# An expert adapter kernel: the first x in three transfers over two queues, with a shorter TensorE warm-up

## The chip, the cores and the metric

The kernel runs on one core of a Trainium2 chip. The metric is the device time of one execution in microseconds (us); lower is better. A core has five engines that run side by side and meet through semaphores: TensorE (PE, matrix products), VectorE (DVE), ScalarE (ACT), GpSimd (POOL) and SyncE (SP, which here only issues transfers). Transfers between memory and the on-chip buffers run on DMA engines. In this kernel SP and ACT issue them, each into a queue of its own.

## The reference

Four batches of 512 tokens with 512 features each. Each batch names one of three experts, and goes through that expert's adapter and layer norm:

```
Wd, bd, Wu, bu, g, b = the weights of expert stream[batch]
h = x @ Wd + bd              # 512 x 512 by 512 x 256
h = gelu(h)
h = x + h @ Wu + bu          # 512 x 256 by 256 x 512
mean, var over the 512 features
out = (h - mean) * rsqrt(var + 1e-5) * g + b
```

All data is float32.

## The kernel before

**Tiling.** x comes transposed, with the features on the 128 partitions in KT = 4 blocks k, and the 512 tokens S along the free dimension. Wd is 4 blocks k of 256 columns (two blocks j of 128), Wu is 2 blocks j of 512 columns. The down product fills `hid_ps` (two banks for each batch parity), the up product fills `y_ps` with one bank for each of four tiles of 128 tokens, t.

**Precision.** A float32 product on PE takes two passes. The kernel instead splits each operand in a high part (`x_hi`, `wd_hi`, `wu_hi`, `hid_hi`) and a remainder (`x_lo` and so on) and makes three faster products of them: high by high, low by high, high by low (lines L483, L487, L491 for down, L535, L537, L541 for up). An exception is block j = 0 of the first batch: `down_whole` (L443 to L448) multiplies the raw float32 blocks, so that it needs only the transfers and no splitting.

**Who computes what.** ACT makes `wd_hi` (L278, L316 for batch 0), `wu_hi` (L284), part of `x_hi` (L274), the residual with bias `x_res` (L292) and the gelu twice, once rounded into `hid_hi` (L298) and once in place (L300). DVE splits the first x blocks (`split_x`, L346 and L348), makes `hid_lo` (L354) and the layer norm: `tile_stats` L365, `centre` L382, `finish` L392. POOL makes the other remainders (`wd_lo` L242 and L220, `wu_lo` L225, `x_lo` L214) and the inverse roots (L230). PE also places the residual into `y_ps` by a transpose with the identity (L520).

**Order.** Every engine's order is written by hand, and an engine that waits holds everything behind it. ACT begins with the two DMA issues of the first x (features in halves of two blocks k each, semaphores `x_in[0][0]` and `x_in[0][1]`). SP first loads the expert index of batch 0 into a register, since the address of the weights depends on it. Then it issues Wd in two pieces (`first_wd_in[0]` for k = 0, 1 and `first_wd_in[1]` for k = 2, 3 and the biases), Wu, and the two halves of x of batch 1. Then it loads the other three indices into registers and goes on with Wd, Wu and the norm's rows of batch 1, x and the weights of batch 2, and so on, with no wait in between. The stores come last.

PE begins with `warm_up`: `WARM_UP_PRODUCTS` = 12 products of the identity with itself, whose result nobody reads. Then `down_whole(0)`, `down(0, 1)`, the residual, and `up` of batch 0. For later batches `down` of both blocks j, then for tiles 0 and 1 the `up` of j = 0 and of j = 1, then tiles 2 and 3. ACT's order in batch b puts `hi_x(b + 1, 0)` and `hi_wd(b + 1)`, which wait for transfers, ahead of `gelu(b, 0)` and `gelu(b, 1)`. DVE's order after the norm's first part of batch b is `finish` of tiles 0 and 1, `lo_hidden(b + 1, 0)`, `finish` of tiles 2 and 3, `lo_hidden(b + 1, 1)`.

The waits of `down_whole` stand in these lines:

```
for k in range(KT):
    if k % HALF == 0:
        pe.wait_ge(x_in[0][k // HALF], DMA)
        pe.wait_ge(first_wd_in[k // HALF], DMA)
    last = nc.tensor.matmul(hid_ps[:, 0, j, :], raw_wd(0, k, k + 1)[:, 0, j * P:(j + 1) * P],
                            x_raw[:, 0, k, :], start=(k == 0), stop=(k == KT - 1))
```

Of the kernel before, what the change touches and what calls it, by code (L numbers as in the profile page):

```python
# [10 lines left out]
P = 128  # L11
WARM_UP_PRODUCTS = 12
EPS = 1e-5
DMA = 16
# [3 lines left out]
def conditional_adapter_kernel(  # L18
# [5 lines left out]
    out: bass.AP,  # L24
):
    B, _, _, HALF, S = x_cols.shape
    KT = 2 * HALF
    H = KT * P
    BN = (weights.shape[2] - BIAS_PAD) // (2 * KT * P) * P
    JT = BN // P  # L30
    TT = S // P


    BIAS0 = KT * BN
    WD_END = BIAS0 + 8
# [8 lines left out]
    with ExitStack() as ctx:  # L44
# [3 lines left out]
        def sem(name):  # L48
            return ctx.enter_context(nc.semaphore(name))


        x_raw = sb("x_raw", [P, B, KT, S])
        w_raw = sb("w_raw", [P, B, WROW])
# [36 lines left out]

        x_in = [[sem(f"x_in{b}{c}") for c in range(2)] for b in range(B)]
        first_wd_in = [sem(f"first_wd_in{c}") for c in range(2)]
# [41 lines left out]
        y_done = sem("y_done")  # L134


        EARLY = KT + HALF
# [11 lines left out]
        block = ctx.enter_context(nc.Block())  # L149

        @block.sync
        def _(sp):
            expert = [sp.value_load(expert_of_batch[0:1, 0:1], min_val=0, max_val=weights.shape[0] - 1)]

            def row_of(b):
                return weights[bass.ds(expert[b], 1), :, :].rearrange("e q n -> (e q) n")

            def load_x(b, c):
                ks = slice(HALF * c, HALF * (c + 1))
                sp.dma_start(x_raw[:, b, ks, :], x_cols[b, c]).then_inc(x_in[b][c], DMA)  # L160

# [16 lines left out]

            sp.dma_start(w_raw[:, 0, 0:HALF * BN], row_of(0)[:, 0:HALF * BN]).then_inc(first_wd_in[0], DMA)
            sp.dma_start(w_raw[:, 0, HALF * BN:WD_END], row_of(0)[:, HALF * BN:WD_END]).then_inc(first_wd_in[1], DMA)  # L180
            load_wu(0)
# [86 lines left out]
        def _(act):  # L268
# [17 lines left out]
            def residual(b):  # L286
                act.wait_ge(wd_in[b], DMA)
                if b >= 2:
                    act.wait_ge(res_placed, TT * (b - 1))
                for k in range(KT):  # L290
                    act.wait_ge(x_in[b][k // HALF], DMA)
                    nc.scalar.activation(x_res[:, b % 2, k, :], x_raw[:, b, k, :], ACT.Identity,  # L292
                                         bias=bias_up(b, k)).then_inc(x_res_done, 1)
# [16 lines left out]

            for c in range(2):
                act.dma_start(x_raw[:, 0, HALF * c:HALF * (c + 1), :], x_cols[0, c]).then_inc(x_in[0][c], DMA)
            nc.scalar.preload_act_table(ACT.Gelu)
# [28 lines left out]
        def _(dve):  # L342
            def split_x(b, k):
                p, n = b % 2, KT * b + k + 1
                dve.wait_ge(x_in[b][k // HALF], DMA)
                nc.vector.tensor_copy(x_hi[:, p, k, :], x_raw[:, b, k, :]).then_inc(early_x_hi_done, 1)  # L346
                dve.wait_ge(early_x_hi_done, n)
                nc.vector.tensor_tensor(x_lo[:, p, k, :], x_raw[:, b, k, :], x_hi[:, p, k, :].bitcast(F32),  # L348
                                        ALU.subtract).then_inc(early_x_lo_done, 1)
# [87 lines left out]
        def _(pe):  # L437
# [5 lines left out]
            def down_whole(j):  # L443
                for k in range(KT):
                    if k % HALF == 0:
                        pe.wait_ge(x_in[0][k // HALF], DMA)
                        pe.wait_ge(first_wd_in[k // HALF], DMA)
                    last = nc.tensor.matmul(hid_ps[:, 0, j, :], raw_wd(0, k, k + 1)[:, 0, j * P:(j + 1) * P],  # L448
                                            x_raw[:, 0, k, :], start=(k == 0), stop=(k == KT - 1))
                last.then_inc(hid_ps_done, 1)  # L450
# [155 lines left out]
```

## Time and profile before

| | |
|---|---|
| time, median of 3 runs | 68.25 us (68.01 to 68.6) |
| time of the profiled execution | 67.71 us |
| its span (first to last instruction) | 65.8 us |
| PE busy | 57.7 us, 88% |
| DVE busy | 49.6 us, 75% |
| POOL busy | 40.3 us, 61% |
| ACT busy | 34.8 us, 53% |
| HBM read, written | 10.50 MB, 4.19 MB |

The profile is one execution of the program. The span begins with the first instruction and ends with the last; 1.9 us of the profiled execution's own time lie outside it. Busy shares are means over the whole span. The page's line on PE in 40 slices shows it busy from the second slice up to about 60 us, and the last 5 us belong to the norm of the last tiles and the stores. The page's mean granted clock of TensorE is 0.991 of full speed. Its rate of the DMA engines is 300 to 430 GB/s in most slices up to 34 us, with a gap in the slices around 12 us.

### The profile page before, as it was taken

The numbers are of one execution on the slowest core, as the hardware profiler recorded it, in microseconds if no ns is written. First come the engines' busy times: TensorE is split into PE (matmuls) and PEld (weight loads), VectorE is DVE, ScalarE is ACT, GpSimd is POOL, SyncE is SP. The second block draws the span as 40 slices with busy tenths as digits, with TensorE's granted clock in tenths as the row PEclk, the third lists the DMA queues.
The fourth block names the chain that finished last, engine by engine and source line by source line (L and its number), as shares of the span: only waits on it lengthen the run. The fifth ranks groups of instructions, "written<-read, shape, count | busy, mean of one in ns | idle before, by whom it ended". The sixth has DMA issues, their size and how long they took to land. (4 is left out here: it accounts for less than half of the span.)

```text
span 65.8 us, 975 instructions
## 1 busy us (share of the span) xinstructions
PE 57.7 (88%) x300; PEld 48.1 (73%) x300; DVE 49.6 (75%) x95; ACT 34.8 (53%) x51; POOL 40.3 (61%) x43
## 2 busy tenths in 40 slices
PE   0999999999999999999999999999999999990000
PEld 0999446898888888868888888888999898870000
DVE  0059912539999998969989894499999979999910
ACT  0700299987897559999940729991056204040000
POOL 4000070794999389999998999999199002327300
PEclk9999999999999999999999999999999999999996
DMA  0899897069999999999995074300000752400750
GB/s 0 319 329 309 309 351 289 10 173 420 274 354 416 423 411 339 414 415 411 413 426 217 17 306 179 157 10 0 0 0 0 319 214 105 159 0 0 258 194 26
DMA packets 4468, 14.75 MB, mean 224 GB/s; under 512 B 496, under 2 KB 496, under 8 KB 4464
## 3 DMA queue, kind: packets, MB, share of 16 engines
q1 hardware_dynamic: 4176, 13.65, 54.8%
q10 hardware_dynamic: 288, 1.05, 4.2%
q8 instruction: 2, 0.03, 0.2%
q14 instruction: 2, 0.02, 0.1%
HBM read 10.50 MB, written 4.19 MB: 223 GB/s over the span
## 5 line engine op out<-in xcount | busy, mean ns | idle before, releaser
L214 POOL TENSOR_TENSOR x_lo<-x_raw,x_hi 128x512 fp32r<-128x512 f32 x10 | 13.2, 1346 | 1.0 <-ACT x_hi L274 1.0
L535 PE MATMUL y_ps<-wu_hi,hid_hi 128*128 128x512 f32 x32 | 13.4, 418 | 0.0
L230 POOL TENSOR_TENSOR rstd<-var_eps,minus_half 128x2 f32<-128x2 f32 (+1 forms) x10 | 6.4, 639 | 10.5 <-DVE var_eps L373 10.5
L541 PE MATMUL y_ps<-wu_hi,hid_lo 128*128 128x512 f32 x32 | 12.7, 397 | 0.0
L537 PE MATMUL y_ps<-wu_lo,hid_hi 128*128 128x512 f32 x32 | 12.5, 392 | 0.0
L365 DVE BATCH_NORM_STATS2 stats<-y_ps 128x6 f32<-128x512 f32 x16 | 10.9, 691 | 2.1 <-PE y_ps L541 1.9
L225 POOL TENSOR_TENSOR wu_lo<-w_raw,wu_hi 128x512 fp32r<-128x512 f32 x8 | 10.4, 1321 | 2.1 <-ACT wu_hi L284 2.1
L382 DVE SCALAR_TENSOR_TENSOR y_ps<-y_ps,mean_var,ln_gb 128x512 f32<-128x512 f32 x16 | 11.5, 750 | 0.0
L392 DVE SCALAR_TENSOR_TENSOR result<-y_ps,rstd,ln_gb 128x512 f32<-128x512 f32 x15 | 10.8, 742 | 0.3
L292 ACT ACTIVATE x_res<-x_raw,w_raw 128x512 f32<-128x512 f32 x16 | 10.2, 711 | 0.0
L520 PE MATMUL y_ps<-ident,x_res 128*128 128x128 f32 x64 | 8.6, 272 | 0.0
L520 PEld LDWEIGHTS y_ps<-ident,x_res 128*128 128x128 f32 x64 | 7.6, 140 | 1.2
L483 PE MATMUL hid_ps<-x_hi,wd_hi 128*128 128x512 f32 x20 | 8.2, 410 | 0.0
L487 PE MATMUL hid_ps<-x_lo,wd_hi 128*128 128x512 f32 x20 | 7.8, 390 | 0.0
L491 PE MATMUL hid_ps<-x_hi,wd_lo 128*128 128x512 f32 x20 | 7.8, 390 | 0.0
L220 POOL TENSOR_TENSOR wd_lo<-w_raw,wd_hi 128x512 fp32r<-128x512 f32 x6 | 7.8, 1299 | 0.0
L346 DVE CAST x_hi<-x_raw 128x512 fp32r<-128x512 f32 x6 | 2.5, 422 | 6.7 <-DMA x_raw<-x_cols 6.6
L541 PEld LDWEIGHTS y_ps<-wu_hi,hid_lo 128*128 128x128 f32 x32 | 6.0, 187 | 1.6 <-DVE hid_lo L354 0.3
L537 PEld LDWEIGHTS y_ps<-wu_lo,hid_hi 128*128 128x128 f32 x32 | 6.1, 189 | 0.9
L535 PEld LDWEIGHTS y_ps<-wu_hi,hid_hi 128*128 128x128 f32 x32 | 6.0, 189 | 0.9
L441 PE MATMUL y_ps<-ident 128*128 128x128 f32 x24 | 5.3, 419 | 1.5 <-POOL ident L236 1.5
L298 ACT ACTIVATE hid_hi<-hid_ps,w_raw 128x512 fp32r<-128x512 f32 x6 | 4.1, 683 | 4.7 <-PE hid_ps L491 4.6
(35 smaller groups left out, 87.4 us busy)
## 6 DMA issues: line engine op xcount, KB each, us to landing
x_raw<-x_cols SPq DMA_DIRECT2D x6, 512.0 KB, 7.7
out<-result SPq DMA_DIRECT2D x6, 512.0 KB, 3.0
w_raw<-weights SPq DMA_DIRECT2D x4, 512.0 KB, 7.4
ln_gb<-ln_rows SPq DMA_DIRECT2D x4, 512.0 KB, 12.5
w_raw<-weights SPq DMA_DIRECT2D x3, 516.0 KB, 8.8
x_raw<-x_cols ACTq DMA_DIRECT2D x2, 512.0 KB, 4.1
out<-result SPq DMA_DIRECT2D x4, 256.0 KB, 2.4
w_raw<-weights SPq DMA_DIRECT2D x1, 260.0 KB, 3.6
```

The costliest lines, as they stand in the source:

```text
L214: nc.gpsimd.tensor_tensor(x_lo[:, b % 2, k, :], x_raw[:, b, k, :], x_hi[:, b % 2, k, :].bitcast(F32), ALU.subtract).then_inc(x_lo_done, 1)
L220: nc.gpsimd.tensor_tensor(wd_lo[:, p, k0:k1, :], raw_wd(b, k0, k1), wd_hi[:, p, k0:k1, :].bitcast(F32), ALU.subtract).then_inc(wd_lo_done, 1)
L225: nc.gpsimd.tensor_tensor(wu_lo[:, b % 2, j, :], raw_wu(b, j, j + 1)[:, 0, :], wu_hi[:, b % 2, j, :].bitcast(F32), ALU.subtract).then_inc( ...
L292: nc.scalar.activation(x_res[:, b % 2, k, :], x_raw[:, b, k, :], ACT.Identity, bias=bias_up(b, k)).then_inc(x_res_done, 1)
L365: nc.vector.bn_stats(stats[:, b % 2, t, :], y_ps[:, t, :]).then_inc(stats_done, 1)
L382: nc.vector.scalar_tensor_tensor(out=y_ps[:, t, :], in0=y_ps[:, t, :], scalar=mean_var[:, p, t, 0:1], in1=ln_gb[:, b, 0, :], op0=ALU.subtract,
L392: nc.vector.scalar_tensor_tensor(out=result[:, p, t, :], in0=y_ps[:, t, :], scalar=rstd[:, p, t:t + 1], in1=ln_gb[:, b, 1, :], op0=ALU.mul ...
L483: nc.tensor.matmul(hid_ps[:, p, j, :], wd_hi[:, p, k, cols], x_hi[:, p, k, :], start=(k == 0), stop=False)
L520: last = nc.tensor.matmul(y_ps[:, t, k * P:(k + 1) * P], x_res[:, b % 2, k, t * P:(t + 1) * P], ident[:], start=(k == 0), stop=False, is_t ...
L535: nc.tensor.matmul(y_ps[:, t, :], hid_hi[:, p, j, rows], wu_hi[:, p, j, :], start=False, stop=False, skip_group_check=True)
L537: nc.tensor.matmul(y_ps[:, t, :], hid_hi[:, p, j, rows], wu_lo[:, p, j, :], start=False, stop=False, skip_group_check=True)
L541: last = nc.tensor.matmul(y_ps[:, t, :], hid_lo[:, p, j, rows], wu_hi[:, p, j, :], start=False, stop=(j == JT - 1), skip_group_check=True)
```

## The change

The first x (1 MB) still lies in the same place on the chip. Its first half (k = 0, 1) is issued by ACT as before. Its second half is now two transfers of 256 KB: k = 2 behind the first half on ACT's queue, and k = 3 on SP's queue, between Wd's two pieces. Each has a semaphore of its own, and ACT, DVE and PE wait for the one of the block that they use. In memory that half of x of batch 0 lies block by block, so that each of the two transfers reads one contiguous stretch, in rows of 2 KB. The warm-up is 9 products instead of 12.

```
-WARM_UP_PRODUCTS = 12
+WARM_UP_PRODUCTS = 9
...
-        x_in = [[sem(f"x_in{b}{c}") for c in range(2)] for b in range(B)]
+        first_x_in = [sem(f"first_x_in{i}") for i in range(1 + HALF)]
+        x_in = [None] + [[sem(f"x_in{b}{c}") for c in range(2)] for b in range(1, B)]
...
+        def x_chunk_in(b, k):
+            return x_in[b][k // HALF] if b else first_x_in[max(0, k - HALF + 1)]
+
+        def first_chunk(k):
+
+            block = x_cols[0, 1].rearrange("q n -> (q n)").rearrange("(k q s) -> k q s", k=HALF, s=S)
+            return block[k - HALF]
...
             sp.dma_start(w_raw[:, 0, 0:HALF * BN], row_of(0)[:, 0:HALF * BN]).then_inc(first_wd_in[0], DMA)
+            sp.dma_start(x_raw[:, 0, KT - 1, :], first_chunk(KT - 1)).then_inc(first_x_in[HALF], DMA)
             sp.dma_start(w_raw[:, 0, HALF * BN:WD_END], row_of(0)[:, HALF * BN:WD_END]).then_inc(first_wd_in[1], DMA)
...
                 for k in range(KT):
-                    act.wait_ge(x_in[b][k // HALF], DMA)
+                    act.wait_ge(x_chunk_in(b, k), DMA)
...
-            for c in range(2):
-                act.dma_start(x_raw[:, 0, HALF * c:HALF * (c + 1), :], x_cols[0, c]).then_inc(x_in[0][c], DMA)
+            act.dma_start(x_raw[:, 0, 0:HALF, :],
+                          x_cols[0, 0].rearrange("q (k s) -> q k s", s=S)).then_inc(first_x_in[0], DMA)
+            act.dma_start(x_raw[:, 0, HALF, :], first_chunk(HALF)).then_inc(first_x_in[1], DMA)
...
                 p, n = b % 2, KT * b + k + 1
-                dve.wait_ge(x_in[b][k // HALF], DMA)
+                dve.wait_ge(x_chunk_in(b, k), DMA)
...
             def down_whole(j):
                 for k in range(KT):
+                    pe.wait_ge(x_chunk_in(0, k), DMA)
                     if k % HALF == 0:
-                        pe.wait_ge(x_in[0][k // HALF], DMA)
                         pe.wait_ge(first_wd_in[k // HALF], DMA)
```

On SP, at the start of the program, the kernel before has these instructions (two of Wd's pieces, 128x512 and 128x520, then Wu, then x of batch 1; the TENSOR_LOADs bring expert indices into registers):

```order
L153 TENSOR_LOAD expert_of_batch
L153 ISA x2
L179 ISA
L179 DMA w_raw<-weights 128x512
L180 ISA
L180 DMA w_raw<-weights 128x520
L166 ISA
L166 DMA w_raw<-weights 128x1024
L160 DMA x_raw<-x_cols 128x1024 x2
L184 TENSOR_LOAD expert_of_batch_ptr
```

The kernel after the change has these at the same place:

```order
L165 TENSOR_LOAD expert_of_batch
L165 ISA x2
L192 ISA
L192 DMA w_raw<-weights 128x512
L193 DMA x_raw<-x_cols 128x512
L194 ISA
L194 DMA w_raw<-weights 128x520
L179 ISA
L179 DMA w_raw<-weights 128x1024
L173 DMA x_raw<-x_cols 128x1024 x2
L198 TENSOR_LOAD expert_of_batch_ptr
```

One transfer of x is new behind Wd's first piece, and everything from Wd's second piece on, the register loads too, stands one issue later.

On PE, at the start, the kernel before has the warm-up (L441), the four products of `down_whole` (L448) and the first ones of `down(0, 1)`:

```order
L441 MATMUL y_ps<-ident 128x128 [waits ident_done]
L441 MATMUL y_ps<-ident 128x128 x11
L448 MATMUL hid_ps<-x_raw,w_raw 128x512 [waits first_wd_in0,x_in00]
L448 MATMUL hid_ps<-x_raw,w_raw 128x512
L448 MATMUL hid_ps<-x_raw,w_raw 128x512 [waits first_wd_in1,x_in01]
L448 MATMUL hid_ps<-x_raw,w_raw 128x512
L483 MATMUL hid_ps<-x_hi,wd_hi 128x512 [waits early_x_hi_done,first_wd_hi_done]
```

After the change the same place reads:

```order
L456 MATMUL y_ps<-ident 128x128 [waits ident_done]
L456 MATMUL y_ps<-ident 128x128 x8
L463 MATMUL hid_ps<-x_raw,w_raw 128x512 [waits first_wd_in0,first_x_in0]
L463 MATMUL hid_ps<-x_raw,w_raw 128x512 [waits first_x_in0]
L463 MATMUL hid_ps<-x_raw,w_raw 128x512 [waits first_wd_in1,first_x_in1]
L463 MATMUL hid_ps<-x_raw,w_raw 128x512 [waits first_x_in2]
L498 MATMUL hid_ps<-x_hi,wd_hi 128x512 [waits early_x_hi_done,first_wd_hi_done]
```

Three warm-up products are gone, and the fourth product of `down_whole` waits for a block of x of its own. Nothing else changes its place on PE.

## Rows read from the trace of the kernel before

**Rows 1.** The page: the span, and PE's busy time.

```profile
span 65.8 us, 975 instructions
PE 57.7 (88%) x300; PEld 48.1 (73%) x300; DVE 49.6 (75%) x95; ACT 34.8 (53%) x51; POOL 40.3 (61%) x43
```

**Rows 2.** Timeline of PE, 1 to 15 us: start, duration, engine, line, instruction, shapes, count.

```profile
1.53 5.32 PE L441 MATMUL y_ps<-ident 128*128 128x128 f32 x24 [1.53 <-POOL ident L236]
6.99 3.67 PE L448 MATMUL hid_ps<-x_raw,w_raw 128*128 128x512 f32 x8
10.10 0.80 PE L483 MATMUL hid_ps<-x_hi,wd_hi 128*128 128x512 f32 x1
...
10.97 0.39 PE L491 MATMUL hid_ps<-x_hi,wd_lo 128*128 128x512 f32 x1
...
13.25 1.91 PE L520 MATMUL y_ps<-ident,x_res 128*128 128x128 f32 x16
```

**Rows 3.** Timeline of SP's issues, 0 to 16 us.

```profile
3.55 0.40 SPq L179 DMA_DIRECT2D w_raw<-weights  x1
4.14 0.34 SPq L180 DMA_DIRECT2D w_raw<-weights  x1
...
5.04 0.98 SPq L160 DMA_DIRECT2D x_raw<-x_cols  x2
12.50 0.35 SPq L163 DMA_DIRECT2D w_raw<-weights  x1
...
15.03 0.34 SPq L163 DMA_DIRECT2D w_raw<-weights  x1
```

**Rows 4.** Transfers: queue, count, size of each, median us from issue to landing.

```profile
out<-result SPq DMA_DIRECT2D x4, 256.0 KB, 2.4
w_raw<-weights SPq DMA_DIRECT2D x1, 260.0 KB, 3.6
w_raw<-weights SPq DMA_DIRECT2D x1, 256.0 KB, 3.3
```

**Rows 5.** Timeline of DVE, ACT and POOL, 3 to 10 us.

```profile
3.93 0.43 DVE L346 CAST x_hi<-x_raw 128x512 fp32r<-128x512 f32 x1 [3.93 <-DMA x_raw<-x_cols]
...
7.86 0.63 ACT L316 ACTIVATE wd_hi<-w_raw 128x512 fp32r<-128x512 f32 x1 [4.93 <-DMA w_raw<-weights]
...
8.64 1.27 POOL L242 TENSOR_TENSOR wd_lo<-w_raw,wd_hi 128x512 fp32r<-128x512 f32 x1 [7.16 <-ACT wd_hi L316]
```

**Rows 6.** Timeline of ACT, 23 to 26 us.

```profile
23.84 1.06 ACT L278 ACTIVATE wd_hi<-w_raw 128x1024 fp32r<-128x1024 f32 x1 [1.51 <-DMA w_raw<-weights]
24.80 0.67 ACT L298 ACTIVATE hid_hi<-hid_ps,w_raw 128x512 fp32r<-128x512 f32 x1
25.37 0.65 ACT L300 ACTIVATE hid_ps<-hid_ps,w_raw 128x512 f32<-128x512 f32 x1
```

**Rows 7.** Timeline of DVE, 26 to 29 us.

```profile
26.06 0.69 DVE L354 TENSOR_TENSOR hid_lo<-hid_ps,hid_hi 128x512 fp32r<-128x512 f32 x1 [0.28 <-ACT hid_ps L300]
26.66 1.40 DVE L392 SCALAR_TENSOR_TENSOR result<-y_ps,rstd,ln_gb 128x512 f32<-128x512 f32 x2
27.98 0.68 DVE L354 TENSOR_TENSOR hid_lo<-hid_ps,hid_hi 128x512 fp32r<-128x512 f32 x1
```

**Rows 8.** Timeline of PE, 27 to 29 us.

```profile
27.26 0.39 PE L541 MATMUL y_ps<-wu_hi,hid_lo 128*128 128x512 f32 x1
...
28.17 0.39 PE L535 MATMUL y_ps<-wu_hi,hid_hi 128*128 128x512 f32 x1
28.40 0.39 PE L537 MATMUL y_ps<-wu_lo,hid_hi 128*128 128x512 f32 x1
28.71 0.50 PE L541 MATMUL y_ps<-wu_hi,hid_lo 128*128 128x512 f32 x1
29.05 0.40 PE L535 MATMUL y_ps<-wu_hi,hid_hi 128*128 128x512 f32 x1
```

**Rows 9.** Waits between 26 and 61 us: in total, times, longest.

```profile
PEld y_ps L541 <- DVE hid_lo L354: 0.3, 1, 0.3
```

**Rows 10.** Stretches: us, busy of each engine, granted clock, DMA share, GB/s.

```profile
4.25:5.25 1.00, 1.00 (x7) 1.00 (x6) 0.97 (x3) 0.00 (x0) 0.00 (x0) 1.00 0.80 234
...
11.25:13.25 2.00, 2.00 (x10) 1.59 (x9) 1.26 (x3) 1.75 (x3) 1.28 (x1) 1.00 0.04 16
```

More of the change, by code:

```diff
@@ L25, in conditional_adapter_kernel @@
 ):
-    B, _, _, HALF, S = x_cols.shape
+    B, _, _, N = x_cols.shape
+    HALF = 2
     KT = 2 * HALF
+    S = N // HALF
     H = KT * P
@@ L159, in load_x @@
                 ks = slice(HALF * c, HALF * (c + 1))
-                sp.dma_start(x_raw[:, b, ks, :], x_cols[b, c]).then_inc(x_in[b][c], DMA)
+                half = x_cols[b, c].rearrange("q (k s) -> q k s", s=S)
+                sp.dma_start(x_raw[:, b, ks, :], half).then_inc(x_in[b][c], DMA)
             def load_wd(b):
@@ L589 @@
     biases = np.concatenate([by_partition(L0_cond_b_down, jt), by_partition(L0_cond_b_up, kt)], axis=2)
+    halves = x.reshape(B, P, tt, 2, kt // 2, P).transpose(0, 3, 5, 4, 2, 1).reshape(B, 2, P, -1)
+    x_cols = np.ascontiguousarray(halves)
+    x_cols[0, 1] = halves[0, 1].reshape(P, kt // 2, S).transpose(1, 0, 2).reshape(P, -1)
     arrays = {
-        "x_cols": np.ascontiguousarray(
-            x.reshape(B, P, tt, 2, kt // 2, P).transpose(0, 3, 5, 4, 2, 1).reshape(B, 2, P, kt // 2, S)),
+        "x_cols": x_cols,
         "expert_of_batch": np.ascontiguousarray(np.asarray(itok_B_1_2).reshape(1, B)),
```

## The prediction

> **What bounds the kernel now.** I read the page first, then the timeline of each engine, then the waits of the later part. TensorE's matmul engine (PE) is busy for 57.7 us of a span of 65.8 [rows 1]. Before its first real product it runs 24 warm-up passes (12 products of two passes each) from 1.53 to 6.85, and the first product of the first batch starts at 6.99 [rows 2]. The warm-up is not what holds it: Wd's first piece is issued by SyncE (SP) at 3.55 [rows 3] and lands 3.3 us later [rows 4], at 6.85. Warm-up and weights end together, so both edits are needed to start earlier. From 6.99 on PE goes from one product to the next. If nothing else entered, every tenth that it starts earlier would be a tenth off the end.
>
> Something else does enter, at about 28 us. The last list of waits shows one stall of PE between 26 and 61 us, 0.3 us of a weight load that is held for `hid_lo` [rows 9]. It belongs to the `up` product L541 at 28.71. Products start 0.23 apart (28.17, 28.40), but this one comes 0.31 after its predecessor and the next another 0.34 later [rows 8], so the matmuls lose 0.19 of those 0.3. I follow it back. The `hid_lo` it needs is written by VectorE (DVE) from 27.98 to 28.66, in a row of work that runs without a pause from 26.06: one `hid_lo`, two `finish` (L392), one `hid_lo` [rows 7]. The operation at 26.06 had itself waited 0.28 us for ScalarE (ACT) to end the second gelu of batch 1, which ran from 25.37 to 26.02; the gelus stand behind `hi_wd(2)`, which had waited 1.51 us for Wd of batch 2 and started when that landed, just before 23.84 [rows 6]. That transfer was issued at 15.03, in the series that SP starts at 12.50 [rows 3]. SP had issued both x pieces of batch 1 by 6.02 and then spent 6.5 us reading three expert indices into registers, while the DMA engines ran dry: 16 GB/s from 11.25 to 13.25 [rows 3, 10].
>
> So there are two chains to the product at 28.71: PE's own, with 0.19 us of slack there, and the one that starts in SP's register loads and goes through Wd of batch 2, ACT and DVE. The second arrives last. PE is dense after it, and what follows is carried along with it.
>
> **The change, part by part.**
>
> Wd's first piece. Ahead of it on the shared DMA engines stood 1024 KB of x; now it is 768 KB. In the trace the first x piece was used at 3.93 [rows 5]; from there the second x piece and Wd's first piece, 768 KB, took until 6.85, which is 0.97 us for each 256 KB. One such block fewer gives 5.88. From the other side, the shortest landing of any 256 KB transfer is 2.4 us (the last stores) [rows 4], which from 3.55 gives 5.95. I take 5.95, and with the 0.11 us between landing and first weight load seen before, PE's first product at about 6.05, 0.9 us earlier.
>
> Warm-up. 23 steps from 1.53 to the last pass's end at 6.85 are about 0.22 us a pass; six passes fewer end it at 5.55. It is 0.5 us short of the new start, so it doesn't hold the product. The pitch also shows its clock. These passes of 128 columns step at twice the pitch of the transposes of the same size (16 in 1.91 us, 0.12 each), and the 8 passes of L448 at 512 columns take 3.67 us, 0.43 each [rows 2]. So the warm-up ran at 1.2 GHz and the products at 2.4. I count on the same rise in spite of the pause.
>
> Wd's second piece and the two x blocks. k = 2 of `down_whole` waits for Wd's second piece. It was issued at 4.14 and landed 3.6 us later, at 7.74 [rows 3, 4]. The bytes up to and with it are the same in both kernels, so I leave it at 7.74. SP has one more issue ahead of it (about 0.5, the spacing of its x issues: two in 0.98), which puts it at 4.6, more than 3 us before the landing, hidden. But on the DMA side there is a risk: ACT's queue now ends about a microsecond sooner, while SP's first packets can't come sooner than before. The rate already dips to 234 GB/s from 4.25 to 5.25 [rows 10], against the 300 to 350 around it. At worst 0.3 us is lost. PE would ask for k = 2 at 6.05 + 4 x 0.43 = 7.77, just when it lands, and k = 3 of x, between the two Wd pieces, is there sooner. So `down_whole` ends 0.75 to 0.85 us sooner.
>
> Next on PE, L491 started at 10.97 and would start at 10.2. It needs `wd_lo`, which GpSimd (POOL) ends at 9.91, after ACT's `wd_hi` at 7.86, which follows the landing of Wd's second piece [rows 5]. That fits with 0.2 us to spare. PE's gain behind `down` is 0.75 us. It is 0.45 if Wd's second piece is the 0.3 late.
>
> What becomes of it. ACT's `wd_hi`, residual, `wu_hi` and first gelu are tied to that second piece and don't move. PE reaches batch 1's `up` 0.75 us sooner. There it first meets `hid_lo` of j = 0, done at 26.75 [rows 7]. L541 of 27.26 would now be due at 26.5, with its weight load 0.23 ahead of it, and comes about 0.5 late [rows 8]. Then it meets `hid_lo` of j = 1, done at 28.66 as before: the loss of 0.19 grows to about 0.45 and L541 starts at 28.71 again. DVE's idle 0.28 grows likewise, since its start at 26.06 hangs on the gelu. The sum at the profiled execution: 0.75 behind `down`, less 0.75 given back in two waits for `hid_lo`, is 0 (the 0.5 and the growth of 0.26 from 0.19 to 0.45), and the span stays 65.8, its time 67.71. The timed runs have a median 0.54 above that (68.25). Where a run is late because PE's clock rises late, PE's chain is the later one and part of the gain counts; the slack of 0.19 beside runs from 68.01 to 68.6 suggests a tenth or two on the median. I say 68.15.
>
> The Trainium skill (DMA: Bandwidth & Descriptors, "Issuing engines are not separate DMA queues") says that the queues of ACT and SP end on the same 16 engines and interleave, so that spreading transfers over them buys only issue time. The trace agrees as far as it goes, since total bytes set the landings above. By that rule alone the change could move only the order of landings, the sum would be 0 for Wd's second piece, and so it is here.
>
> **The rivals.**
>
> B, the gain comes through. If in most runs PE's own chain is the later one at 28.7 (a Wd of batch 2 that lands 0.6 us sooner than in the profile would do: 0.75 less the 0.19), 0.75 comes off: 67.5; halfway, 67.85. For it: the margin between the chains is only 0.19, and the median run is slower than the profiled one. Against: nothing in the change makes that transfer sooner, and the profiled run shows the other order. I give 0.12 to the whole and 0.10 to a part.
>
> C, the clock stays low (the one that ends slower). Between warm-up's end near 5.55 and the first product near 6.05 PE now pauses for 0.5 us, where before it paused 0.1. The rise came about 5.0 us after the first pass, at the warm-up's very end. It decides from a rise later than about 8.2 on: PE at the lower clock from 6.05 to then has lost 1.1, which uses up the 0.9 of its earlier start and the slack. If the rise comes as long after 6.05 as it came after 1.53, it comes at 11.05; until then passes take 0.86 instead of 0.43, so 5.8 of the 8 are done, and the rest end near 12.0, where before it was 10.10. That is 1.9 late, less the slack of 0.19: 1.7 us, 69.95. Each microsecond that the rise comes sooner takes 0.5 off, so a rise at 9.3 gives 69.1. For it: the margin was small. Against: the pause is short beside the stretches of work before and behind it. Chance 0.13.
>
> D, SP's later series. The register loads begin 0.5 us later (one more issue ahead). If they take their 6.5 us whatever is in the queues, the whole series, Wd of batch 2, the gelu and L541 come 0.5 us later: 68.7. For it: the one earlier read, of one index, had SP issuing at 3.55, so a read alone is long. Against: 6.5 us is more than twice that, and it ends about when the queues run dry, so it looks as if it waited for them; then a later begin is absorbed. Chance 0.15.
>
> The skill (Runtime: NRT & Kernel Launch, "The launch sequence") calls such a load a round trip to HBM of some 1.3 us. By it the loads would not wait for the queues at all and D would hold; the 6.5 us here speaks for waiting, but no row shows what for.
>
> **How the numbers follow.** Forecast A, the gain is absorbed: 0.50, 68.0 to 68.4. B 0.22, C 0.13, D 0.15. A difference of 1% (0.68 us) is about what a measurement of this kernel can tell. Faster by more: the whole of B and a little of its part, 0.15. Slower by more: C and a sliver of D, 0.15. Within: 0.70. The range goes from the whole of B, 67.45, to D with a tenth or two on top, 68.9; it leaves out C.
>
> **What would show it.** Right: first L448 near 6.05, Wd's second piece near 7.74, L491 near 10.2, but ACT's L278 of batch 2 still near 23.84, and PE losing some 0.9 us at L541 of batch 1 for `hid_lo`. Step by step wrong: first L448 after 6.4 (the transfer price); L448 passes at 0.86 (C); SP's issue at 12.50 moved to 13.0 (D), or moved forward, with L278 before 23.5 (B). A span that is shorter while L278 hasn't moved would refute the chain through Wd of batch 2.

## The result, and the profile after

The changed kernel takes 68.77 us (median of 20 runs, 67.97 to 69.68), the kernel before beside it 68.22 (20 runs): a ratio of 1.0098, 95% interval 1.0061 to 1.0135. It is slower by about 0.55 us, where the forecast was 68.15, no change. 68.77 lies inside the range given. Some executions of either kernel are over 1.5% slower than its fastest, and the ratios, here and below, leave those out while the medians count all, so the two need not agree.

Two executions of the changed kernel were profiled. The first took 69.4 us, more than its median, the second (named `after_b`) 68.1, less than its median. I show both, because their starts differ, and rest the account on what both show. Lines have moved: L463 is the old L448 (`down_whole`), L498 the old L483, L556 the old L541 (`up` with `hid_lo`), L361 and L363 the old L346 and L348 (`split_x`), L369 the old L354 (`hid_lo`), L331 the old L316 (`wd_hi` of the second piece), L292 the old L278.

The page of the first: span and busy time of the engines, beside [rows 1].

```profile
span 67.2 us, 964 instructions
PE 58.5 (87%) x294; PEld 47.7 (71%) x294; DVE 51.2 (76%) x95; ACT 34.6 (52%) x51; POOL 40.5 (60%) x43
```

Its timeline on PE (start, duration, engine, line, instruction, count, idle time before and what ended it), against [rows 2]:

```profile
1.54 4.21 PE L456 MATMUL y_ps<-ident 128*128 128x128 f32 x18 [1.54 <-POOL ident L250]
6.30 5.73 PE L463 MATMUL hid_ps<-x_raw,w_raw 128*128 128x512 f32 x8 [0.55 <-DMA w_raw<-weights]
11.46 0.79 PE L498 MATMUL hid_ps<-x_hi,wd_hi 128*128 128x512 f32 x1
...
34.63 0.40 PE L498 MATMUL hid_ps<-x_hi,wd_hi 128*128 128x512 f32 x1
...
60.22 0.40 PE L556 MATMUL y_ps<-wu_hi,hid_lo 128*128 128x512 f32 x1
```

The same engine in `after_b`:

```profile
core 0 of [0], span 65.9 us
...
6.22 1.96 PE L463 MATMUL hid_ps<-x_raw,w_raw 128*128 128x512 f32 x4 [0.80 <-DMA w_raw<-weights]
8.70 1.96 PE L463 MATMUL hid_ps<-x_raw,w_raw 128*128 128x512 f32 x4 [0.52 <-DMA w_raw<-weights]
10.09 0.80 PE L498 MATMUL hid_ps<-x_hi,wd_hi 128*128 128x512 f32 x1
...
58.92 0.40 PE L556 MATMUL y_ps<-wu_hi,hid_lo 128*128 128x512 f32 x1
```

And products of the kernel before that the rows ahead of the prediction don't hold, the first of batch 2 and the last two of `up`:

```profile
33.39 0.39 PE L483 MATMUL hid_ps<-x_hi,wd_hi 128*128 128x512 f32 x1
...
58.74 0.39 PE L537 MATMUL y_ps<-wu_lo,hid_hi 128*128 128x512 f32 x1
58.97 0.40 PE L541 MATMUL y_ps<-wu_hi,hid_lo 128*128 128x512 f32 x1
```

The first product starts at 6.30 and 6.22 instead of 6.99. None of it is left at 10.1: in `after_b` PE waits a second time, 0.52 us, in the middle of the same group, for Wd's second piece, and L498 starts at 10.09 where L483 had started at 10.10 [rows 2]. In the first execution the 8 passes took 5.73 us instead of 3.67, and L498 came at 11.46: the first five passes stood 0.85 to 0.98 apart, as at the lower clock, and the last two 0.43. (The profile's column of the granted clock reads 1.00 there all the same, so it is the step between passes that shows it.)

Now the end. In `after_b` the last product starts 0.05 earlier than in the kernel before, yet the execution took 68.1 us against 67.71. From the start of the last `up` product to the end of the execution it is 68.1 - 58.92 = 9.18 us, and 69.4 - 60.22 = 9.18 in the other profile of the changed kernel. Before, it was 67.71 - 58.97 = 8.74. The comparison at the end of the next section finds one of these two lengths, within 0.06 us, in every profile of the study.

SP's issues and the use of what they bring, first execution of the changed kernel, against [rows 3, 5, 6, 7]:

```profile
3.45 0.40 SPq L192 DMA_DIRECT2D w_raw<-weights  x1
3.90 0.54 SPq L193 DMA_DIRECT2D x_raw<-x_cols  x1
4.63 0.34 SPq L194 DMA_DIRECT2D w_raw<-weights  x1
...
5.53 0.91 SPq L173 DMA_DIRECT2D x_raw<-x_cols  x2
12.86 0.35 SPq L176 DMA_DIRECT2D w_raw<-weights  x1
...
8.24 0.63 ACT L331 ACTIVATE wd_hi<-w_raw 128x512 fp32r<-128x512 f32 x1 [5.31 <-DMA w_raw<-weights]
...
24.46 1.06 ACT L292 ACTIVATE wd_hi<-w_raw 128x1024 fp32r<-128x1024 f32 x1 [1.47 <-DMA w_raw<-weights]
...
12.80 1.48 DVE L361 CAST x_hi<-x_raw 128x512 fp32r<-128x512 f32 x1 [4.34 <-DMA x_raw<-x_cols]
14.31 1.66 DVE L363 TENSOR_TENSOR x_lo<-x_raw,x_hi 128x512 fp32r<-128x512 f32 x1
...
29.11 0.68 DVE L369 TENSOR_TENSOR hid_lo<-hid_ps,hid_hi 128x512 fp32r<-128x512 f32 x1
```

Wd's second piece is used at 8.24 (8.65 in `after_b`) instead of 7.86. SP's later series starts at 12.86 instead of 12.50. The first x of batch 1 reaches DVE at 12.80 (11.66 in `after_b`), where in the kernel before it was 11.17:

```profile
11.17 0.43 DVE L346 CAST x_hi<-x_raw 128x512 fp32r<-128x512 f32 x1 [2.71 <-DMA x_raw<-x_cols]
11.63 0.69 DVE L348 TENSOR_TENSOR x_lo<-x_raw,x_hi 128x512 fp32r<-128x512 f32 x1
```

The windows of 4.25 to 5.25 us, last two columns the DMA share and GB/s, of the changed kernel and then of `before_w9`, which has the old transfers (the profiled execution of the kernel before: 0.80 and 234, [rows 10]):

```profile
4.25:5.25 1.00, 1.00 (x7) 1.00 (x6) 0.96 (x3) 0.00 (x0) 0.00 (x0) 1.00 0.61 150
```

```profile
4.25:5.25 1.00, 1.00 (x7) 1.00 (x6) 0.97 (x3) 0.00 (x0) 0.00 (x0) 1.00 0.97 377
```

With 256 KB less in ACT's queue, the DMA engines ran 150 GB/s in this microsecond (162 in `after_b`). That is the hole the prediction named as a risk. Whether it is what holds up Wd's second piece is taken up below, with `k3_last_w12`.

### The profile page after: what moved, and what is told of

The parts are those of the page before. It is cut to its first block and busy times, and to the rows that moved or that the text cites. A ratio compares the mean times of both kernels' runs of the same rounds, so it can differ in the third digit from the quotient of the medians.

```text
span 67.2 us, 964 instructions
## 1 busy us (share of the span) xinstructions
PE 58.5 (87%) x294; PEld 47.7 (71%) x294; DVE 51.2 (76%) x95; ACT 34.6 (52%) x51; POOL 40.5 (60%) x43
## 5 line engine op out<-in xcount | busy, mean ns | idle before, releaser
L556 PE MATMUL y_ps<-wu_hi,hid_lo 128*128 128x512 f32 x32 | 12.6, 394 | 0.0
L244 POOL TENSOR_TENSOR rstd<-var_eps,minus_half 128x2 f32<-128x2 f32 (+1 forms) x10 | 6.4, 640 | 10.2 <-DVE var_eps L388 10.1
L361 DVE CAST x_hi<-x_raw 128x512 fp32r<-128x512 f32 x6 | 3.6, 596 | 8.5 <-DMA x_raw<-x_cols 8.5
L498 PE MATMUL hid_ps<-x_hi,wd_hi 128*128 128x512 f32 x20 | 8.2, 411 | 0.0
L556 PEld LDWEIGHTS y_ps<-wu_hi,hid_lo 128*128 128x128 f32 x32 | 6.0, 187 | 1.4
L363 DVE TENSOR_TENSOR x_lo<-x_raw,x_hi 128x512 fp32r<-128x512 f32 x6 | 6.1, 1017 | 0.2
```

The costliest lines, as they stand in the source:

```text
L498: nc.tensor.matmul(hid_ps[:, p, j, :], wd_hi[:, p, k, cols], x_hi[:, p, k, :], start=(k == 0), stop=False)
L556: last = nc.tensor.matmul(y_ps[:, t, :], hid_lo[:, p, j, rows], wu_hi[:, p, j, :], start=False, stop=(j == JT - 1), skip_group_check=True)
```

## The experiments

The theories, at first: A, the earlier products are absorbed; C, the warm-up of 9 leaves the clock low; D, SP's register loads, and all behind them, come one issue later. Later ones: Wd's second piece is late; the x of batch 1 is late and meets a busy DVE. Each kernel was timed beside the kernel before on the same chip, in 5 rounds.

**The warm-up alone.**

```
-WARM_UP_PRODUCTS = 12
+WARM_UP_PRODUCTS = 9        # in the kernel before: before_w9
```

> The kernel before with 9 warm-up products and its transfers as they were. Wd's first piece still lands near 6.85, so PE pauses from about 5.55 to 6.99. Theory of the pause (a pause between warm-up and first product postpones the rise of PE's clock): most or all of the 8 passes of the first products at 0.86 us instead of 0.43, L483 starts near 12 to 13 instead of 10.10, time 69.2 to 70.5, ratio 1.015 to 1.03. Theory of the transfers (the slowdown comes from the new order of the transfers, and the warm-up length is harmless): 68.2, ratio 1.00.

68.08 us beside 68.04, ratio 0.9985 (0.9932 to 1.0038). Its PE timeline, and its waits for `hid_lo` up to 36 us:

```profile
6.21 3.67 PE L448 MATMUL hid_ps<-x_raw,w_raw 128*128 128x512 f32 x8 [0.46 <-DMA w_raw<-weights]
```

```profile
PEld y_ps L541 <- DVE hid_lo L354: 0.8, 2, 0.4
```

Two things follow. With the old transfers the first product starts at 6.21, so Wd's first piece lands there as early as it does with the new ones (2.6 us behind its issue, against 2.7 and 2.6 in the two profiles of the changed kernel and 3.3 in the one of the kernel before); what PE started 0.78 sooner was given back, batch 2's first product being at 33.58 against 33.39 (A). And after a pause of 0.46 us the passes ran at 0.43 us each.

**The warm-up in the changed kernel**: 12, 11 and 10 products instead of 9.

> The changed transfers with the old 12 warm-up products. The warm-up ends at 6.85 and the first product follows at once, though Wd's first piece is there by 6.2. Theory of the pause: no pause, so the passes run at 0.43 again, time 68.0 to 68.4, ratio 0.997 to 1.003. Theory of the transfers: SP's later series (12.86 instead of 12.50) alone makes it slower by 0.36, 68.6, ratio 1.005 or more.

> The changed transfers with 11 warm-up products. The warm-up ends near 6.4, behind the landing of Wd's first piece near 6.2, so there is no pause and PE starts 0.45 earlier than before. Theory of the pause together with the absorbed gain: 68.0 to 68.3, ratio 0.997 to 1.002. If the gain at PE's start comes through: 67.8, ratio 0.993. Theory of the transfers: 68.6.

> The changed transfers with 10 warm-up products. The warm-up ends near 6.0 and leaves a pause of 0.2 to 0.3 before the product near 6.25. Theory of the pause: between the kernel with 11 and the one with 9, nearer the latter if any pause postpones the rise: 68.4 to 68.8. Theory of the transfers: 68.6, the same as with 9, 11 or 12.

Beside 68.04 us they take 68.67, 68.79 and 69.06, ratios 1.0126 (1.0064 to 1.0189), 1.0137 (1.0083 to 1.0191) and 1.0165 (1.0088 to 1.0242). With 9 it was 68.77. There is no gain in more warm-up: the medians' 1% isn't the clock. The timeline of PE and ACT in `after_w12`:

```profile
6.30 1.96 PE L463 MATMUL hid_ps<-x_raw,w_raw 128*128 128x512 f32 x4
9.37 1.95 PE L463 MATMUL hid_ps<-x_raw,w_raw 128*128 128x512 f32 x4 [1.11 <-DMA w_raw<-weights]
```

```profile
9.32 0.63 ACT L331 ACTIVATE wd_hi<-w_raw 128x512 fp32r<-128x512 f32 x1 [6.39 <-DMA w_raw<-weights]
```

Wd's second piece is used at 9.32, 1.46 us later than in the kernel before, and PE waits 1.11 us for it.

**One more issue on SP, nothing else** (in the kernel before: the second half of x of batch 1 in two transfers, ahead of the register loads; what waits for it counts both).

```
-            load_x(1, 1)
+            for k in range(HALF, KT):
+                sp.dma_start(x_raw[:, 1, k, :], x_cols[1, 1][:, k - HALF, :]).then_inc(x_in[1][1], DMA)
```

> The kernel before with one more issue on SP ahead of the three register loads: the second half of x of batch 1 in two transfers of 256 KB, same bytes, same order. Theory of the later series (the register loads take their time whatever is queued, so one issue more moves all of SP's later transfers): SP's L163 at 12.9 instead of 12.5, everything behind Wd of batch 2 0.4 to 0.5 later, 68.45, ratio 1.006. Theory of Wd's second piece (the slowdown comes from that piece landing late): it isn't touched here, 68.05, ratio 1.000.

> The kernel before with one more issue ahead of SP's register loads (x of batch 1, second half, in two transfers), once more. If the later register loads are the whole cause: within 0.15 of after_b. If the changed transfers cost something besides (Wd's second piece and x of batch 1 landing later): 0.2 or more below after_b, ratio 1.003 to 1.006 against 1.009 to 1.013.

The second is the same kernel again, beside the changed kernel again, on one chip:

> The changed kernel once more, as it is, on the same chip and in the same rounds as the kernel before with one more issue. Both theories expect ratio 1.006 to 1.013, about 0.55 above the kernel before.

68.56 us beside 68.13 (1.0060, 1.0024 to 1.0096), and 68.56 beside 68.25 (1.0035, 0.9992 to 1.0078). There the changed kernel takes 68.79 (1.0065, 1.0020 to 1.0109). So one more issue on SP, with the first x and the warm-up as they were, costs 0.43 and 0.31 us of the change's 0.55 and 0.54. When I saw this I read it as D. The place of the cost is shown below, and it is another one.

**The third block of x moved** (changed kernel, 12 warm-up products): on ACT's queue behind the other x, which takes the issue off SP; or on SP behind Wd's second piece instead of ahead of it.

```
-            sp.dma_start(x_raw[:, 0, KT - 1, :], first_chunk(KT - 1)).then_inc(first_x_in[HALF], DMA)
             sp.dma_start(w_raw[:, 0, HALF * BN:WD_END], row_of(0)[:, HALF * BN:WD_END]).then_inc(first_wd_in[1], DMA)
+            sp.dma_start(x_raw[:, 0, KT - 1, :], first_chunk(KT - 1)).then_inc(first_x_in[HALF], DMA)
```

> The first x in three transfers, but all on ACT's queue, with 12 warm-up products: SP's order is that of the kernel before. Both theories (the later series; Wd's second piece late) have their cause on SP's queue, so both expect 68.0 to 68.2, ratio 0.998 to 1.003, Wd's second piece by 6.8 to 7.8 and SP's series at 12.5. If the split itself cost something (rows of 2 KB, three semaphores), it would stay near 68.6.

> The changed kernel with 12 warm-up products and the block k = 3 issued behind Wd's second piece instead of ahead of it. SP has the same number of issues ahead of the register loads as in the changed kernel. Theory of the later series alone: no difference to the changed transfers with 12 products, 68.6, ratio 1.010. Theory of Wd's second piece alone: that piece lands by 7.0, PE does not wait in the middle of the first products, 68.05 to 68.2, ratio 1.000 to 1.002. Both: 68.4.

On ACT's queue: 68.47 beside 68.13, ratio 0.9963 (0.9913 to 1.0013); its runs fall in two groups, 67.4 to 67.9 and 68.4 to 68.9, so this one is inconclusive. Behind Wd's second piece: 69.17, 1.0148 (1.0083 to 1.0212). There Wd's second piece is back at 7.12 and PE is early again (L498 at 9.36), and then stops for `hid_lo` (timeline of ACT, waits up to 36 us):

```profile
7.12 0.63 ACT L331 ACTIVATE wd_hi<-w_raw 128x512 fp32r<-128x512 f32 x1 [4.20 <-DMA w_raw<-weights]
```

```profile
PEld y_ps L556 <- DVE hid_lo L369: 1.4, 2, 1.0
```

Repairing the wait that is seen at the start brought no time back, and in the profile the next wait is the one for DVE (A again).

The window of 4.25 to 5.25 us in the same execution:

```profile
4.25:5.25 1.00, 1.00 (x6) 1.00 (x6) 0.96 (x3) 0.00 (x0) 0.00 (x0) 1.00 0.64 182
```

The hole is there, nearly as in `after_w12` (147 GB/s), and still Wd's second piece is used 2.2 us earlier than there. What is late instead is the block k = 3, whose landing took 4.3 us from its issue at 4.50. So in these two profiles the order on SP's queue decides which of the two comes late; that the hole is why one of them must is not shown.

**The register loads moved to the start** (in the kernel before: all four indices are loaded first, and without the bounds checks on them, so that nothing stops SP later; the same in the changed kernel).

```
-            expert = [sp.value_load(expert_of_batch[0:1, 0:1], min_val=0, max_val=weights.shape[0] - 1)]
+            _, expert = nc.values_load_multi_w_load_instructions(
+                expert_of_batch[0:1, 0:B], engines=(mybir.EngineType.SP,), min_val=0, max_val=weights.shape[0] - 1,
+                skip_runtime_bounds_check_because="the inputs hold 1 or 2")
...
-            _, others = nc.values_load_multi_w_load_instructions(
-                expert_of_batch[0:1, 1:B], engines=(mybir.EngineType.SP,), min_val=0, max_val=weights.shape[0] - 1)
```

> The kernel before with all four expert indices loaded at the start, in one pair of loads, and their bounds checks left out, so that SP's series has no stop. Wd of batch 2 then is issued near 9 instead of 15.03 and lands several us sooner; the DMA engines have no gap near 12 us. Theory of two chains (PE's own, and the one through SP's loads and Wd of batch 2, within 0.2 us of each other): only the 0.2 of PE's stall and DVE's waits is to be had, and the first product stays near 6.2 to 6.9, so 67.7 to 68.0, ratio 0.995 to 0.999. If the series sets the end in the timed runs by more than the profile shows: 67.0 to 67.5.

> The changed kernel (9 warm-up products) with all four expert indices loaded at the start without bounds checks, so that no register load stands behind the extra issue. Compare with load4 (67.57 beside a kernel before of 68.13). Theory that the later series is the whole cause: the same as load4, ratio 0.992. Theory of VectorE's chain: x of batch 1 still lands at 12 or later behind k = 3 on SP's queue, so most of the loss to load4 stays, ratio 0.999 to 1.006.

> load4 once more (the kernel before with all four indices loaded at the start, no bounds checks), now on the same chip and in the same rounds as the changed transfers with that edit. Both theories expect about 67.5, ratio 0.991 to 0.995.

> The changed kernel with all four indices loaded at the start, beside load4_b. If the register loads' later start was what the change cost, and its first products are otherwise worth nothing, it equals load4_b within 0.2. If the new order of the first transfers helps once the loads are gone: 0.3 less than load4_b, 67.2, ratio 0.985 to 0.989. If the late x of batch 1 is a cost of its own: 0.3 or more above load4_b, 67.8.

`load4`: 67.57 beside 68.13 (0.9990, 0.9943 to 1.0036), again 67.88 beside 68.02 (1.0003, 0.9969 to 1.0037). The change with it: 67.27 beside 68.28 (0.9833, 0.9779 to 0.9887) in one series of runs, and 67.98 beside 68.02 (0.9952, 0.9906 to 0.9997) in a second one. SP's series now starts at 5.97 instead of 12.50 (timeline of `load4`):

```profile
4.89 0.90 SPq L163 DMA_DIRECT2D x_raw<-x_cols  x2
5.97 0.34 SPq L166 DMA_DIRECT2D w_raw<-weights  x1
```

On the kernel before this brings nothing that two measurements confirm, so the series of 12.50 isn't what sets its time. On the changed kernel it takes the cost away: beside `load4_b`, in the same rounds, the difference is 0.10 us.

**The x of batch 1** (its two transfers exchanged; its first block ahead of Wu, with the loads at the start; its first half and the gelu ahead of Wu's work in the changed kernel; and in the kernel before, DVE's split of it put behind both `hid_lo`).

```
-            load_x(1, 0)
             load_x(1, 1)
+            load_x(1, 0)         # x11_first
...
             load_x1(0)           # load4_x1k0: 256 KB, ahead of load_wu(0)
...
-            load_wu(0)
             load_x(1, 0)
+            load_wu(0)           # after_x10_first; gelu(0, 0) ahead of hi_wu(0) on ACT
...
-            split_x(1, 0)
             lo_hidden(0, 0)
             lo_hidden(0, 1)
+            split_x(1, 0)        # split_later
```

> The kernel before with the two halves of x of batch 1 issued in the other order, so that the half which VectorE splits first (k = 0) comes 512 KB later. SP's issues are as many as before, and the first x, Wd and Wu aren't touched. Theory of VectorE's chain (VectorE takes x of batch 1 ahead of its first hid_lo and then works with almost no pause until the second hid_lo of batch 1, which sets the end): L346 of batch 1 starts near 12.4 instead of 11.2 to 11.5, meets GpSimd's wu_lo and runs at 1.0 to 1.5 instead of 0.43, the end comes 0.7 to 1.3 later, ratio 1.010 to 1.018. Theory of SP's later series and theory of Wd's second piece: nothing moves, 68.1, ratio 1.00.

> The kernel before with VectorE's two operations on x of batch 1, k = 0 (L346, L348), behind the two hid_lo of batch 0 instead of ahead of them. Theory of VectorE's chain: they ran in an idle stretch and now lengthen the dense one by 1.1 to 2.3, the end comes 0.7 to 2.0 later, ratio 1.010 to 1.030. Theory of the chain through Wd of batch 2 and ACT alone: VectorE had 0.28 of slack there and PE 0.19, a cost of at most 0.8 to 1.9 only if VectorE is dense; if VectorE has pauses that take it up, 68.1, ratio 1.00.

> load4 (the kernel before with all indices loaded at the start) with the first block (k = 0, 256 KB) of x of batch 1 issued ahead of Wu, and the second block behind it. Theory of VectorE's chain: the block lands near 8.5 to 9, VectorE splits it in 1.1 us before GpSimd's wu_lo begins, and its chain up to the second hid_lo of batch 1 starts earlier, 0.3 to 0.8 less than load4: 66.9 to 67.3, ratio 0.983 to 0.989. Theory of Wd of batch 2 alone: as load4, 67.6, ratio 0.992; Wu later by 0.75 could cost as much.

> The changed kernel with all indices loaded at the start and with x of batch 1, k = 0, issued ahead of Wu. Theory of VectorE's chain: L346's cast of that block starts near 10 instead of 12 and stays clear of GpSimd's wu_lo, second cast of batch 1 by 14.5 to 15.0, 66.7 to 67.1, ratio 0.978 to 0.984, as load4_x1k0 or a little better. If the earliest products don't matter: the same as load4_x1k0, 67.06.

> The changed kernel (register loads where they were) with the first half of x of batch 1 issued ahead of Wu, the number of issues unchanged, and ScalarE's first gelu ahead of wu_hi, since Wu comes later. Theory that x of batch 1 landing late costs: that half lands near 11.2 instead of 12.2 to 12.9, VectorE's second cast of batch 1 starts 0.5 to 1 sooner, 68.0 to 68.4 where the changed kernel has 68.77 (ratio 0.998 to 1.003). Theory of SP's later series alone: nothing gained, ratio 1.007 to 1.012; a Wu that is late for the first up product would show as a wait of PE for wu_lo.

`x11_first`: 68.40 beside 68.28 (1.0080, 1.0031 to 1.0129). `split_later`: 69.19 (1.0133, 1.0076 to 1.0191), and PE waits for the `finish` behind it. `load4_x1k0`: 67.06 (0.9834, 0.9772 to 0.9896), but with the change, in a later series, `after_load4_x1k0`, 67.99 beside 68.02 (0.9985, 0.9944 to 1.0026). `after_x10_first`: 69.08 beside 68.02 (1.0095, 1.0051 to 1.0138). Timeline of DVE in `x11_first`, then waits of PE in `split_later`:

```profile
13.23 1.39 DVE L346 CAST x_hi<-x_raw 128x512 fp32r<-128x512 f32 x1 [4.84 <-DMA x_raw<-x_cols]
```

```profile
PE y_ps L520 <- DVE result L392: 1.5, 1, 1.5
```

A split done later costs 0.9 us, and a late first x of batch 1 between 0.1 (medians) and 0.5 (ratio): DVE has no pause from its second cast of batch 1 to the second `hid_lo` of batch 1, 12.0 us in the changed kernel (17.09 to 29.11), and every `hid_lo` and `finish` behind it moves along. But bringing that x forward in the changed kernel didn't repair it. No version was faster than both kernels in two series of runs: the two that gained over 1%, `after_load4` and `load4_x1k0`, have six runs each of one series, and `after_load4` didn't repeat it.

**All profiles together.** Eighteen experiments and the two given kernels leave 20 profiles. For each I took the start of the last `up` product from the timeline of PE, and subtracted it from that execution's own time. Between the first product of batch 2 and that last one there are 25.55 to 25.60 us in every profile, and from it to the issue of the last store 3.74 to 3.77. The rest, from the last product to the end of the execution, falls on two lengths with nothing between. Part of it lies inside the span and part outside; the outside part can be read in every timed run, since each has its time and its span, and the means are given.

| kernels | SP's instructions | last `up` product to end, us | of it inside the span | outside it, mean of all runs | SP: last branch to the next instruction | from that to SP's last |
|---|---|---|---|---|---|---|
| before, before_w9, x11_first, split_later, k3_on_act_w12 | 80 | 8.73 to 8.79 | 6.81 to 6.82 | 1.93 to 1.95 | 0.14 | 0.44 |
| load4 and load4_b, load4_x1k0, after_load4 and _b, after_load4_x1k0 | 69 to 71 | 8.74 to 8.79 | 6.54 to 6.58 | 2.18 to 2.22 | 0.16 | 0.15 |
| the changed kernel (twice), w10, w11, w12, k3_last_w12, after_x10_first, before_issue6 (twice) | 81 | 9.13 to 9.18 | 6.95 to 6.98 | 2.18 to 2.20 | 0.47 | 0.22 |

The last two columns are from SP's own records in the trace, where after the wait for the last store there is a branch, then a DRAIN instruction, and a semaphore instruction as the last. Between `before` and `before_issue6` no other engine's number of instructions differs. Three of the rows from which the column of ends comes, in `before_issue6_b` (own time 68.72), `k3_on_act_w12` (68.86) and `after_load4_b` (67.95), timeline of PE:

```profile
59.54 0.40 PE L542 MATMUL y_ps<-wu_hi,hid_lo 128*128 128x512 f32 x1
```

```profile
60.13 0.40 PE L556 MATMUL y_ps<-wu_hi,hid_lo 128*128 128x512 f32 x1
```

```profile
59.19 0.40 PE L556 MATMUL y_ps<-wu_hi,hid_lo 128*128 128x512 f32 x1
```

9.18, 8.73 and 8.76. The kernels with 81 instructions on SP pay 0.4 us behind the last store. The kernel before pays it too when all it gets is one more issue on SP; the new first x doesn't pay it when its third block goes over ACT's queue, or when the register loads need fewer instructions. Of the 0.4, 0.14 lies inside the span and about 0.26 outside it. The kernels with 69 to 71 instructions have the longer outside part as well, and come out even because 0.25 is missing inside. So there are three ends and not two, and it is the pause of 0.3 us on SP that moves: between DRAIN and the last instruction with 80, ahead of DRAIN with 81, nowhere in the records with 69 to 71.

If this part is taken off each median, what is left is the time up to the last product. Against the kernel before of the same rounds (also less its 8.74):

| | median less median of before, us | of it at the end | up to the last product |
|---|---|---|---|
| changed kernel | +0.55, again +0.54 | 0.44, 0.43 | +0.11, +0.11 |
| before_issue6 | +0.43, again +0.31 | 0.41, 0.44 | +0.02, -0.13 |
| before_w9 | +0.04 | 0.05 | 0 |
| after_w12, w11, w10 | +0.63, +0.75, +1.02 | 0.42, 0.42, 0.43 | +0.21, +0.33, +0.59 |
| k3_last_w12 | +1.04 | 0.39 | +0.65 |
| after_x10_first | +1.06 | 0.40 | +0.66 |
| after_load4_b | -0.04 | 0.02 | -0.06 |
| k3_on_act_w12 | +0.34 | -0.01 | +0.35 |
| load4, load4_b | -0.56, -0.14 | 0.01, 0.05 | -0.57, -0.19 |
| x11_first, split_later | +0.12, +0.91 | 0, 0.01 | +0.12, +0.90 |
| after_load4, load4_x1k0, after_load4_x1k0 | -1.01, -1.22, -0.03 | 0, 0.01, 0.01 | -1.01, -1.23, -0.04 |

Where median and ratio disagree, as for `x11_first` (0.8% by the ratio, some 0.5 us) and `k3_on_act_w12` (below 1 by the ratio), the right column carries that doubt.

So about 0.43 of the change's 0.55 us is paid at the very end of the program and comes with the sixth issue on SP, whatever it carries. About 0.1 is left for everything that happens at the start; by the interval of the ratio (0.4 to 0.9 us in all) it lies between 0 and 0.5, and which of the changes at the start it belongs to these runs don't tell. That the number of SP's instructions decides, and not something else that goes with one more issue, is argued from the table, and what delays SP isn't settled: a kernel with a further instruction on SP that moves nothing, which would test it, wasn't run. The Trainium skill (Runtime: NRT & Kernel Launch, "Instruction fetch mechanics") says that a taken branch whose target isn't in the pages already held forces a fetch first. That would suit a cost that depends on where the code after the branch lies, and it is a candidate only: no run here shows the fetch.

## Why the prediction was wrong, and where it was right

**The step that failed: the end was left out of the sum.** The sum was made up to PE's product at 28.71, and "PE is dense after it, and what follows is carried along with it". From batch 2's first product on that held to 0.05 us, 25.55 to 25.60 up to the last one. But I took the end of the program as fixed with it, and it grew from 8.74 to 9.18. SP's added issue was costed twice, as 0.5 us hidden behind a landing and as rival D; at the place where it is paid, the program's end, I hadn't looked at all. Without this term the changed kernel would stand near 68.3, inside "68.0 to 68.4".

**Wd's first piece, 0.9 us earlier: wrong.** The price of 0.97 per 256 KB came from one execution, whose first product at 6.99 was late. From issue to landing the piece took 3.3 us there, and 2.5 to 2.8 in eight other profiles with the old 1 MB of x ahead of it. In the ten with the changed order it took 2.5 to 2.8 too: one block fewer ahead bought nothing. The other bound, 2.4 us for a 256 KB transfer on idle engines, was too low for one that shares them: 2.7 in the changed kernel's list of transfers.

**Wd's second piece, "left at 7.74", the risk "at worst 0.3": undersized.** It was used between 7.93 and 9.32 in the nine profiles with the changed transfers and k = 3 ahead of it. The base was also the late execution: the old order gave 6.70 to 7.31 in the eight other profiles, beside that 7.86. The argument that the bytes up to it are the same was true and didn't decide: with k = 3 behind it instead of ahead of it the piece was used at 7.12. How much of the rest is the hole of 4.25 to 5.25, these runs don't separate.

**Absorption (A): right as a mechanism, little used by the change.** In the changed kernel PE loses only 0 and 0.3 us at `hid_lo`, not 0.9, because its gain is spent earlier, on Wd's second piece (`after_b`) or on slow passes (the first profile). Elsewhere PE's starts differ by up to 0.8 us without a trace of it behind batch 1 (`before_w9`), and with the second piece early PE waited 1.4 us for `hid_lo` (`k3_last_w12`). The root that I gave, Wd of batch 2 and SP's series at 12.50, is wrong or at least not alone: `load4` starts that series 6.5 us sooner, and it gained nothing that repeated. What the runs show is DVE itself, dense from the second cast of batch 1 on.

**D, the loads take their 6.5 us whatever is queued: left open, and it isn't the price paid.** The gap from the end of the x issues to the next issue was 6.48 before (6.02 to 12.50), and 6.42 (6.44 to 12.86) and 6.29 in the changed kernel, whose series comes 0.36 and 0.15 later. But it varies from one profile to another by more than the issue that was added: 6.17 and 5.55 in the two of `before_issue6`, whose series starts at 12.59 and 12.05, and 7.21 in `k3_on_act_w12`. What a later series costs is inside the 0.1 that is left up to the last product. The 68.7 that rival D gave is close to the measured 68.77 for the wrong reason.

**C, the clock: it happens, but isn't the result.** In the first profiled execution five of the passes stood 0.85 to 0.98 apart, and L498 was 1.36 later than before, where C had up to 1.9. The profile of `after_x10_first`, also with 9 warm-up products, shows it too (8 passes in 5.93 us). In `after_b`, with a longer pause of 0.80 us, and in `before_w9`, it didn't happen, and the medians for 9 to 12 products show no gain from a longer warm-up.

## What to carry to other kernels

Split a measured difference by subtracting a milestone from the execution's own time: if the part behind the last real work differs between two kernels, no chain through the work will explain it. Before a stall at the start is repaired, ask which engine is dense behind it; in `before_w9` and `k3_last_w12` what PE gained at the start was gone by batch 2, and PE had waited for DVE. And take the price of a transfer from more than one execution: the landing that the prediction rested on moved by 0.8 us with nothing changed.

## What was not expected of the hardware

- The end of an execution is 8.73 to 8.79 or 9.13 to 9.18 us behind the last product, and one more DMA issue on SP switched between the two, in two kernels with quite different first transfers.
- The later register loads keep SP from issuing for 5.5 to 7.2 us. SP's records of the kernel before have two load instructions there, of 3.97 and 1.39 us (2.97 and 2.17 in `after_b`). Two such instructions at the program's start, when ACT was only issuing the first x, took 0.87 and 1.42, and 0.84 and 1.44 in `load4`, where they bring all four indices. That the queued transfers make the difference isn't shown.
- Casts and subtractions of x on DVE took 0.43 and 0.69 us in every case where POOL had no long operation beside them. Beside one they took up to 1.5 and 1.8, though not always (the cast at 17.09 in the changed kernel took 0.41). In the changed kernel's first profile (`wu_lo` on POOL from 12.69 on, L361 at 12.80 above) the pair took 3.1 us instead of 1.1, so a transfer that is a microsecond late can cost DVE two more.
